# Cross-attention: subtracting the row maxima for two key chunks at once

**Profile.** How to read it: one execution, slowest core, us unless ns; L and a number is a source line. 1 busy time by engine, 2 the same in 40 slices (tenths; PEclk the granted TensorE clock), 3 DMA queues, 4 the chain that set the end, 5 groups by cost and what they waited for, 6 DMA issues and landing times. The chain is left out here.

```text
span 971.3 us, 16518 instructions
## 1 busy us (share of the span) xinstructions
PE 827.4 (85%) x5488; PEld 503.2 (52%) x5488; DVE 640.9 (66%) x1078; ACT 456.0 (47%) x629; POOL 519.0 (53%) x360
## 2 busy tenths in 40 slices
PE   3768898986699999999999999999999985199930
PEld 3545565654455555555555555655565343077830
DVE  1666878776468878887888788878888457112216
ACT  1454566553446564656565555555565322033210
POOL 4121222110277777777787778686868607525432
PEclk9988999997899999999999999999999997599975
DMA  6990231213601110111011100111010011214304
GB/s 203 259 209 2 58 98 48 77 48 98 191 1 55 55 54 6 48 54 54 17 37 54 54 29 25 54 54 37 17 54 32 1 45 51 65 50 131 97 27 125
DMA packets 78394, 64.89 MB, mean 67 GB/s; under 512 B 5138, under 2 KB 66506, under 8 KB 78232
## 3 DMA queue, kind: packets, MB, share of 16 engines
q1 hardware_dynamic: 72632, 57.28, 20.6%
q0 software_dynamic: 3040, 6.11, 2.0%
q10 hardware_dynamic: 2688, 1.05, 0.5%
HBM read 35.59 MB, written 28.33 MB: 66 GB/s over the span
## 5 line engine op out<-in xcount | busy, mean ns | idle before, releaser
L1217 POOL TENSOR_TENSOR psum<-psum,probsx 128x1024 f32<-128x1024 f32 (+1 forms) x128 | 313.5, 2449 | 11.1
L395 DVE TENSOR_REDUCE halves<-mx 128x2 f32<-128x668 f32 x256 | 212.5, 851 | 72.3 <-PE mx L361 69.3
L1347 ACT ACTIVATE probsx<-sc 128x1024 f32<-128x1024 f32 x192 | 196.1, 1024 | 64.7 <-PE sc L1272 55.6
L1292 PE MATMUL sc<-probsx,v 128*64 128x512 f32 x640 | 154.7, 604 | 2.1 <-ACT probsx L1347 1.1
L1217 POOL TENSOR_TENSOR psum<-probsx 128x1024 f32<-128x1024 f32 x32 | 76.8, 2398 | 110.8 <-ACT probsx L1347 110.8
L1385 DVE RECIPROCAL rdenx<-denx 128x512 f32<-128x512 f32 x32 | 107.3, 3353 | 28.5 <-ACT denx L1357 28.5
L509 POOL TENSOR_SCALAR_AFFINE_SELECT probs<-probs 128x256 f32<-128x256 f32 x64 | 25.4, 410 | 138.7 <-ACT probs L888 138.7
L361 PE MATMUL mx<-ks,qs 64*128 64x334 f32 x512 | 83.7, 341 | 7.4 <-ACTq L237 7.4
L1292 PEld LDWEIGHTS sc<-probsx,v 128*64 128x64 f32 x640 | 39.2, 136 | 94.9 <-issue 69.6
L1266 PE MATMUL sc<-qs,ks 64*128 64x512 f32 x384 | 86.2, 442 | 0.4 <-ACT probsx L1347 0.4
L1270 PE MATMUL sc<-qs,ks 64*128 64x512 f32 x384 | 76.9, 392 | 0.0
(11 more groups left out here) (232 smaller groups left out, 1424.2 us busy)
## 6 DMA issues: line engine op xcount, KB each, us to landing
v<-vals SPq DMA_DIRECT2D x32, 384.0 KB, 3.4
vals<-vout SPq DMA_DIRECT2D x20, 512.0 KB, 3.3
w<-wpair SPq DMA_DIRECT2D x30, 256.0 KB, 4.0
xslots<-empty SPq DMA_DIRECT2D x16, 325.0 KB, 9.3
xe<-xslots SPq DMA_DIRECT2D x8, 325.0 KB, 3.2
yrows<-zero SPq DMA_DIRECT2D x4, 512.0 KB, 5.7
vals<-zero SPq DMA_DIRECT2D x4, 512.0 KB, 6.7
wf<-in_L_ffn_c_fc SPq DMA_DIRECT2D x8, 256.0 KB
```

Source lines behind the costliest of these rows:

```text
L395: self.maxed.done(dve.tensor_reduce(self.halves[:, k, t, :], self.mx[k][:, :, 0:HALF], AX_X, ALU.max, negate=True))
L1217: summed.done(pool.tensor_tensor(psum[s][rows, :, :], probs[rows, :, 0, :] if c == 1 else psum[s][rows, :, :], probs[rows, :, c, :], ALU.add))
L1292: last = pe.matmul(o_ps[head[h], :], v[s][:, c, head[h]], probs[:, h, c, :], start=(c == 0), stop=(c == FULL - 1))
L1347: expd.done(act.activation(probs[rows, :, c, :], sc[c % 2][rows, :, :], ACT.Exp, scale=CROSS_SCALE))
```

**Old kernel.**

- time, median of 3 runs: 974.57 us (974.55 to 975.36)
- profiled execution, its own time: 973.08 us
- its span in the trace: 971.3 us
- mean granted TensorE clock: 0.94 of full speed
- busy: TensorE (PE): 827.4 us, 85%
- busy: VectorE (DVE): 640.9 us, 66%
- busy: GpSimd (POOL): 519.0 us, 53%
- busy: ScalarE (ACT): 456.0 us, 47%

**Reference program.**

```python
kv_input = jnp.concatenate([x, lat], axis=1)     # 666 keys
k, v = jnp.split(kv_input @ Wkv, 2, axis=-1)
q, k, v = (split_heads(q), split_heads(k), split_heads(v))   # q = lat @ Wq
dots = jnp.einsum('bhid,bhjd->bhij', q, k) * scale
attn = jax.nn.softmax(dots, axis=-1)
out = jnp.einsum('bhij,bhjd->bhid', attn, v)
```

**Modification.** The helper tile that holds the negated maxima now has them at rows 0, 32, 64 and 96 instead of 0 and 64: each head's maxima stand twice. One group of four products, each on 32 rows, now serves two chunks. It closes the accumulation of the even chunk in `sc[0]` (`stop`) and opens that of the next, odd chunk in `sc[1]` (`start`), both heads each. The odd chunk's other six products then accumulate onto it. The group is issued after the even chunk's six products and waits for what has to release `sc[1]`: for chunk 0, the copy of the previous step's output and its last exponential; for chunks 2 and 4, the exponential of the chunk before. The odd chunk has no such wait of its own any more.

```diff
+QUARTER = DH // 2
...
-        self.joined.done(dve.tensor_tensor(self.nmax[:, :, 0:P:DH], self.halves[:, 0, :, :], self.halves[:, 1, :, :], ALU.min))
+        twice = lambda k: self.halves[:, k, :, :].unsqueeze(3).broadcast_to([P, NT, 2, 2])
+        self.joined.done(dve.tensor_tensor(self.nmax[:, :, 0:P:QUARTER].rearrange("p t (h r) -> p t h r", h=2),
+                                           twice(0), twice(1), ALU.min))
...
-                elif c == 1:
-                    o_out.before(pe, j, 1)
-                    expd.before(pe, j, KC)
-                else:
+                elif c % 2 == 0:
                     expd.now(pe, j, c - 1)
...
                 for h in range(2):
-                    pe.matmul(o[:, h, :], k_hi[s][head[h], keys_at], q_hi[s][head[h], :], start=True, stop=False)
+                    pe.matmul(o[:, h, :], k_hi[s][head[h], keys_at], q_hi[s][head[h], :], start=(c % 2 == 0), stop=False)
                 for h in range(2):
                     pe.matmul(o[:, h, :], k_hi[s][head[h], keys_at], q_lo[s][head[h], :], start=False, stop=False)
                 for h in range(2):
-                    pe.matmul(o[:, h, :], k_lo[s][head[h], keys_at], q_hi[s][head[h], :], start=False, stop=False)
+                    last = pe.matmul(o[:, h, :], k_lo[s][head[h], keys_at], q_hi[s][head[h], :], start=False, stop=(c % 2 == 1))
+                if c % 2:
+                    score.done(last)
+                else:
+                    shifts(j, s, c)
+
+            def shifts(j, s, c):
+
+                if c == 0:
+                    o_out.before(pe, j, 1)
+                    expd.before(pe, j, KC)
+                else:
+                    expd.now(pe, j, c)
                 for h in range(2):
-                    last = pe.matmul(o[:, h, :], ones_r[head[h], :], shift[s][head[h], :], start=False, stop=True)
+                    for k in range(2):
+                        rows = slice((2 * h + k) * QUARTER, (2 * h + k + 1) * QUARTER)
+                        ins = pe.matmul(sc[k][:, h, :], ones_r[rows, :], shift[s][rows, :], start=(k == 1), stop=(k == 0))
+                        if k == 0:
+                            last = ins
                 score.done(last)
```

**Estimate beforehand.** The prediction took the chain between scores and exponentials, and behind it the value products, to set the pace. Two gaps longer by 0.29 us in 32 steps, about 19 us more, gave 994 us, range 981 to 1011.

**Outcome.** The kernel now needs 6.9% more time.

The changed kernel takes 1040.02 us (1038.89 to 1047.27, 4 runs) against 974.56 us (972.34 to 975.36, 4 runs): a ratio of 1.069, 95% interval 1.064 to 1.074. That is 65.5 us more, or about 2.05 us for each of the 32 steps. The prediction, 994 us, had the sign and less than a third of the size.

A forecast was written before the change was run, and what follows sets the result against it.

The forecast's parts named there:

- The gaps of the exponentials: ScalarE's gaps ahead of chunks 2 and 4: each about 0.63 us against 0.34, about 19 us more over 32 steps.
- A later end of the exponentials delays the whole step: The first value product starts 0.05 us after the last exponential ends, so a later end there delays the step.
- ScalarE's wait for the row products: ScalarE's waits for the row products, 55.6 us before the change, should grow by about 19 us.
- The forecast's worst case: If the four quarters run only two at a time, each opening costs 0.23 us more, up to 22 us on top.
- The other way that the prediction weighed: TensorE sets the pace and 3 x 0.23 x 32 us come off, for 952 us; faster by over 0.2%: 0.11.

**Why the prediction had the direction and missed the size.**

**The main cause.** The change makes the shared products of chunks 2 and 4 wait for the exponential of the chunk before. That moves everything behind the exponentials later by 0.7 to 0.9 us a step, while GpSimd's five additions of exponentials run on. VectorE's normalising product (the outputs times the reciprocals of the denominators) has two inputs from SBUF and stands behind such an addition: in the kernel before it ended 0.55 us after the fourth addition in 31 of 32 steps, in the changed kernel 0.55 us after the fifth in 30. VectorE splits the next step's queries and keys only after it, and TensorE idles at the start of each step: its idle time ahead of the products for the maxima grew from 7.4 to 31.4 us. The wait alone, put into the kernel before with its products as they were, took 1026.05 against 973.68 us: 52.4 us, with the same late normalising product. With this product reading one input from PSUM, and the join of the two half-maxima written as a reduction with one input, the changed kernel took 995.2 instead of 1040.0 us, the kernel before 968.5 instead of 973.7 us. So 26.7 of the 65.5 us are the score chain's own loss, and the other 39 or so follow from VectorE standing behind GpSimd.

**A loop, not a sum.** In the changed kernel a step takes 18.07 us, from one first addition of GpSimd (515.59) to the next (533.66). It is closed: additions until 527.76; normalising product ends at 528.31; keys split at 529.68; TensorE's products until the first exponential at 531.50; the exponentials of two chunks until 533.50; then GpSimd starts again. The parts are 12.17, 0.55, 1.37, 1.82, 2.00 and 0.16 us. In the kernel before this loop was open: the normalising product ran before the fifth addition, and a step took 16.07 us on average (64.27 us for four).

**The gaps of the exponentials: right after the change, misread before it.** The forecast put each of the two gaps at 0.63 us. Measured: 0.68 us. It is the wait that does this: added alone to the kernel before, it gave 0.67 us. But the gaps before, taken as 0.34 us from one step (0.37 and 0.30), were 0.22 us each in the next, 0.28 us on average over the two. So each gap grew by 0.40 and not by 0.29 us, which makes 26 instead of 19 us in 32 steps.

**"A later end of the exponentials delays the whole step": this step of the argument failed.** The prediction counted the delay once, at its own size, 19 us, and had no term for VectorE or GpSimd. It asked which engine the exponentials hold up, and not what else would now meet in time. With the wait alone the kernel lost 52.4 us where the gaps make 25. ScalarE's wait for the row products, forecast to grow by about 19 from 55.6 us, came to 127.2 us, and to 87.3 us with VectorE's wait for GpSimd removed. Without that interference the loss was 26.7 us, close to what the gaps make. That the time was then 995.2 us, next to the forecast 994, is in part luck: the kernel before gained 5 us by the same edits.

**The forecast's worst case, the four products on 32 rows running only two at a time: no.** From the shared group of four to the next products took 0.44 us (530.86 to 531.30), and 0.43 us from a group of only two such products. Four cost no more than two.

**The other way that the prediction weighed, 952 us by three pairs of products saved on TensorE: not there to be had.** 3 x 0.23 us a step were to come off. But going from 64 to 32 rows and back costs about 0.4 us (1.00 against 0.61 us for the same stretch of products), three times a step: 1.2 us, more than the 0.7 us saved. With each chunk's own pair of row products on 32 rows and nothing shared, the kernel took 1051.9 us.

**What fell on the way.** The most striking line after was the join of the half-maxima, 288 to 1907 ns. Written as a reduction with one input it took 189 ns, and the kernel still took 1041.4 us: the wait went on to the normalising product, 1692 to 2591 ns.

**A smaller part: TensorE's clock.** In the profiled execution of the changed kernel, six of the 31 stretches from step to step are 18.6 to 19.1 us long, where others like them take 18.0 us; together that is about 5 us. In each of them TensorE ran for a while at a granted clock of 0.5 (1.2 GHz), after the idle time at the step's start: in one it was busy for 2.53 us of the 4 us from 380 us on, and the mean granted clock of the next 4 us was 0.66. In the kernel before the granted clock was 1.00 from 300 to 760 us. Why it fell in these six steps and not in others, which begin with much the same idle time, no run shows.

**What stays open.** 39 us is a difference of differences, not the measure of one edit; the 5 us of the lower clock are in it. Split the other way, the wait alone makes 52.4 of the 65.5 us, and about 13 us come with the products on 32 rows, those 5 us among them, as the granted clock was 1.00 from 300 to 800 us with the wait alone. Nor was the cost of the row change measured apart from the interference.

**What to carry to other kernels.**

Before moving an operation on a shared chain, look at which two-input VectorE operations run beside GpSimd's work and how much room each has until the next GpSimd operation starts: with the join made short, one normalising product came 0.13 us after the fourth addition's end, just behind the start of the fifth, and took 2.85 us instead of 0.69. If a VectorE operation becomes longer without an edit, suspect a wait, as here; follow its end to another engine's, and remove the interference at the operation that gates the next step (an input in PSUM, or a one-input form), since curing an earlier one can hand the wait on, as it did here. Sharing one product between two buffers joins their waits: ask what ran in the time between them.

**What the runs showed of the hardware.**

A VectorE operation with two SBUF inputs stood behind a running GpSimd addition that reads SBUF: 2.85 us for a product that takes 0.69 us with one input in PSUM, and also 0.69 us with both in SBUF in the last step, when GpSimd had no addition left. GpSimd stood too: an addition that began while this product ran took 2.70 us against 2.36. Operations with one SBUF input beside the same additions kept their times: the reciprocal 3.35 us, the reduced join 0.19 us. The Trainium skill's page "SBUF — State Buffer", section "Who interferes with whom", says that a VectorE instruction with two SBUF inputs contends with a GpSimd instruction that reads SBUF; this trace agrees. The loser's end comes 0.55 us after GpSimd's, less than the 0.69 us it needs alone; the spans on GpSimd are rough in such a trace, so the 0.14 us between the two are not to be read further.

A group of four products on 32 rows each took as long as a group of two (0.44 and 0.43 us to the next products), which fits four row quarters running at once, into four PSUM banks. The change from products on 64 rows to 32 and back cost about 0.4 us (1.00 against 0.61 us for the same stretch).
